# Cross attention over 257 keys: two full key tiles and one key apart, in place of three partial tiles

### What does this kernel compute?

```python
def cross(queries, keys, values):                 # 16 heads of 32
    scores = einsum('bhqd,bhkd->bhqk', q, k) / sqrt(32)
    return einsum('bhqk,bhkd->bhqd', softmax(scores), v)    # heads joined
x = x + cross(layernorm(x), ctx, ctx)             # 32 queries, 257 keys, each sequence
x = x + self_attention(layernorm(x))              # 16 heads, four projections
x = x + moe(layernorm(x))                         # 64 experts, 8 of them per token, and a shared one
```

### What does the change do?

Each sequence's first 256 keys become two key tiles of 128 and the 257th is treated apart. The probabilities are no longer divided by their sums before the transposes. The products with the values take two heads at a time: 64 value features by the 64 queries of two heads, of which the half that pairs a head's values with its own queries is kept, so 16 products stand in place of 48. The accumulated sum of each exponential row lands in column 257 of the probabilities, beside the 257th key's exponential in column 256. GpSimd spreads these two numbers over a grid of heads, and one small product per sequence brings both to token layout. The 257th context row is loaded to all 32 query partitions; GpSimd weighs it and adds it to `x`. Transposing back, dividing by the sums and adding to `x` are done tile by tile within the loop. The values run three turns behind the scores and the transposes one.

```diff
-            V = sb("a_V", [P, 4, 3, D])
-            PR = sb("a_PR", [P, 3, G, SK])
-            PTa = sb("a_PTa", [P, 2, 2, G, P])
-            PTb = sb("a_PTb", [KR, 2, G, P])
-            AT = sb("a_AT", [P, G, T])
+            V = sb("a_V", [P, 4, 2, D])
+            PR = sb("a_PR", [P, 3, G, SK + 1])
+            PT = sb("a_PT", [P, 2, 2, G, P])
+            AT = sb("a_AT", [P, 2, 2 * G, P])
+            VL = sb("a_VL", [P, 2, D])
+            LK = sb("a_LK", [P, D])
+            OT = sb("a_OT", [P, D])
+            place = sb("a_place", [P, G, 4, 2])
+            PL = sb("a_PL", [P, 2, G, 4, 2])
+            fold = sb("a_fold", [P, SQ])
+            rs = sb("a_rs", [P, 2, H])
+            lw = sb("a_lw", [P, 2, H])
             mx = sb("a_mx", [P, 2, G])
             nm = sb("a_nm", [P, 2, G])
-            sm = sb("a_sm", [P, 2, G])
-            rs = sb("a_rs", [P, 2, G])
...
+            LV = 3
+
+            def tile_ending(b, lag):
+
+                return (b - lag) // 4 if b >= lag + 3 and (b - lag) % 4 == 3 and (b - lag) // 4 < TT else None
+
+            def sums(t):
+
+                return ps[:, 7, 256 + 32 * (t % 2):288 + 32 * (t % 2)].rearrange("p (c v) -> p c v", v=2)
+
+            def halved(v, half):
+
+                return v.rearrange("p (c w d) -> p c w d", w=2, d=DH)[:, :, half, :]
...
-                    sp.dma_start(V[0:KC, b % 4, 0:2, :], ctx_v[b, 0:2 * KC, :].rearrange("(k p) d -> p k d", p=KC)).then_inc(v_in[b % 4], 16)
-                    sp.dma_start(V[0:KR, b % 4, 2, :], ctx_v[b, 2 * KC:SK, :]).then_inc(v_in[b % 4], 16)
+                    sp.dma_start(V[:, b % 4, :, :], ctx_v[b]).then_inc(v_in[b % 4], 16)
+
+                def last_row(b):
+
+                    if b >= 8 and b % 4 == 0:
+                        sp.wait_ge(lk_ready, b // 4 - 1)
+                    sp.dma_start(VL[SQ * (b % 4):SQ * (b % 4) + SQ, b // 4 % 2, :], ctx_l[b:b + 1, :].to_broadcast([SQ, D])).then_inc(vl_in[b // 4 % 2], 16)
...
+                    last_row(b)
...
+                pool.wait_ge(ident_ready, 1)
+                for n in range(4 * G):
+                    g, h = n // 4, n % 4
+                    c = h ^ g
+                    if n >= 1:
+                        pool.wait_ge(made, 2 + n)
+                    pool.memset(place[32 * c:32 * c + 32, g, h, :], 1.0).then_inc(made, 1)
+
+                def spread(b):
+
+                    pool.wait_ge(exp_done, 4 * b + 4)
+                    if b >= 2:
+                        pool.wait_ge(sel_done, b - 1)
+                    pool.tensor_tensor(PL[:, b % 2, :, :, :],
+                                       PR[:, b % 3, :, SK - 1:SK + 1].rearrange("p g (o v) -> p g o v", o=1).to_broadcast([P, G, 4, 2]),
+                                       place[:, :, :, :], ALU.mult).then_inc(spread_done, 1)
+
+                def add_last(t):
+
+                    pool.wait_ge(lw_ready, t + 1)
+                    pool.wait_ge(vl_in[t % 2], 64 * (t // 2 + 1))
+                    if t >= 1:
+                        pool.wait_ge(last_added, t)
+                    pool.tensor_tensor(LK[:, :].rearrange("p (c d) -> p c d", c=H), VL[:, t % 2, :].rearrange("p (c d) -> p c d", c=H),
+                                       lw[:, t % 2, :].rearrange("p (c o) -> p c o", o=1).to_broadcast([P, H, DH]),
+                                       ALU.mult).then_inc(lk_ready, 1)
+                    pool.wait_ge(lk_ready, t + 1)
+                    pool.tensor_tensor(X[:, t, :], X[:, t, :], LK[:, :], ALU.add).then_inc(last_added, 1)
+
+                pool.wait_ge(made, 2 + 4 * G)
+                for b in range(B + 5):
+                    if 1 <= b <= B:
+                        spread(b - 1)
+                    t = tile_ending(b, 3)
+                    if t is not None:
+                        add_last(t)
...
-                def column(g, h):
-
-                    c = (g + h) % 4
-                    return slice(32 * c, 32 * c + 32)
 
                 def scores(b):
 
@@ -262,62 +320,73 @@
                             pe.wait_ge(exp_done, 4 * (b - 1) + g + 1)
                         for h in range(4):
                             r = slice(32 * h, 32 * h + 32)
-                            last = pe.matmul(ps[column(g, h), g, 0:SK], XT[r, g, at], K[r, i, g, :], start=True, stop=True,
+                            c = h ^ g
+                            last = pe.matmul(ps[32 * c:32 * c + 32, g, 0:SK], XT[r, g, at], K[r, i, g, :], start=True, stop=True,
                                              skip_group_check=True)
                         if g % 2 == 1:
                             last.then_inc(s_done, 1)
 
                 def turn(b):
 
-                    pe.wait_ge(pr_ready, b + 1)
+                    pe.wait_ge(exp_done, 4 * b + 4)
                     if b >= 1:
-                        pe.wait_ge(pta_ready, b)
-                        pe.wait_ge(ptb_ready, b)
+                        pe.wait_ge(pt_ready, b)
                     for g in range(G):
                         for k in range(2):
-                            pe.transpose(ps[0:KC, 4 + k, g * P:(g + 1) * P], PR[:, b % 3, g, k * KC:(k + 1) * KC], ident[:, :])
-                        last = pe.transpose(ps[0:KR, 6, g * P:(g + 1) * P], PR[:, b % 3, g, 2 * KC:SK], ident[:, :])
+                            last = pe.transpose(ps[:, 4 + k, g * P:(g + 1) * P], PR[:, b % 3, g, k * P:(k + 1) * P], ident[:, :])
                     last.then_inc(t_done, 1)
 
                 def values(b):
 
                     i = b % 4
-                    pe.wait_ge(pta_ready, b + 1)
-                    pe.wait_ge(ptb_ready, b + 1)
-                    pe.wait_ge(v_in[i], 32 * (b // 4) + 32)
-                    if b >= 1:
-                        pe.wait_ge(at_ready, b)
+                    pe.wait_ge(pt_ready, b + 1)
+                    pe.wait_ge(v_in[i], 16 * (b // 4) + 16)
                     for g in range(G):
-                        for k in range(3):
-                            for h in range(4):
-                                r = slice(32 * h, 32 * h + 32)
-                                w = slice(g * P + 32 * h, g * P + 32 * h + 32)
-                                v = V[0:KC, i, k, w] if k < 2 else V[0:KR, i, 2, w]
-                                q = column(g, h)
-                                pt = PTa[0:KC, b % 2, k, g, q] if k < 2 else PTb[:, b % 2, g, q]
-                                last = pe.matmul(ps[r, 7, g * SQ:(g + 1) * SQ], v, pt, start=(k == 0), stop=(k == 2),
-                                                 skip_group_check=True)
+                        for k in range(2):
+                            for m in range(2):
+                                c = 64 * (m ^ (g // 2))
+                                last = pe.matmul(ps[64 * m:64 * m + 64, 7, 64 * g:64 * g + 64],
+                                                 V[:, i, k, g * P + 64 * m:g * P + 64 * m + 64], PT[:, b % 2, k, g, c:c + 64],
+                                                 start=(k == 0), stop=(k == 1), skip_group_check=True)
                     last.then_inc(pv_done, 1)
 
-                def turn_back(t):
-
-                    pe.wait_ge(exp_done, 4 * B)
+                def to_tokens(b):
+
+                    t, j = b // 4, b % 4
+                    pe.wait_ge(spread_done, b + 1)
+                    if b == 0:
+                        pe.wait_ge(fold_made, 1)
+                    pe.matmul(ps[32 * j:32 * j + 32, 7, 256 + 32 * (t % 2):288 + 32 * (t % 2)], fold[:, :],
+                              PL[:, b % 2, :, :, :].rearrange("p g h v -> p (g h v)"), start=True, stop=True,
+                              skip_group_check=True).then_inc(sel_done, 1)
+
+                def turn_back(t, half):
+
                     pe.wait_ge(at_ready, 4 * t + 4)
-                    if t >= 4:
-                        pe.wait_ge(x1_ready, t - 3)
+                    if 2 * t + half >= 1:
+                        pe.wait_ge(back_taken, 2 * t + half)
                     for g in range(G):
-                        last = pe.transpose(ps[:, t % 4, g * P:(g + 1) * P], AT[:, g, t * P:(t + 1) * P], ident[:, :])
+                        last = pe.transpose(ps[:, 6, g * P:(g + 1) * P], AT[:, t % 2, 2 * g + (half ^ (g % 2)), :], ident[:, :])
                     last.then_inc(back_psum, 1)
 
-                for b in range(B + 4):
+                for b in range(B + 6):
                     if b < B:
                         scores(b)
-                    if b >= 4:
-                        values(b - 4)
-                    if 2 <= b <= B + 1:
-                        turn(b - 2)
-                    for t in tiles_back(b):
-                        turn_back(t)
+                    if b > LV:
+                        pe.wait_ge(at_ready, min(b - LV, B))
+                    weighed = tile_ending(b - 1, 2)
+                    if weighed is not None:
+                        pe.wait_ge(lw_ready, weighed + 1)
```

(128 more changed lines are left out.)

### Where does the old version spend its time?

The page is one execution under the profiler, slowest core; times in us unless marked ns, Lnnn a source line. Parts: engine busy times, 40 slices in busy tenths (PEclk is TensorE's granted clock), DMA queues, the critical chain, the costliest instruction groups (busy, mean ns, idle before and its releaser), DMA issues.

```text
span 2494.3 us, 54951 instructions
## 1 busy us (share of the span) xinstructions
PE 2406.8 (96%) x22810; PEld 1959.0 (79%) x22810; DVE 1981.7 (79%) x1894; ACT 1689.3 (68%) x2121; POOL 569.7 (23%) x410
## 2 busy tenths in 40 slices
PE   6779989999999999999999999999999999999998
PEld 4557777778888888888888888888888888888886
DVE  7785667657899899988878989988778878877795
ACT  5553443336888788878777878877667767766784
POOL 0000020002223232332222223322222222212221
PEclk9989999999999999999999999999999999999999
DMA  8760042347999899999988999999888888878894
GB/s 231 217 212 1 3 168 88 112 160 271 360 378 383 325 374 388 384 340 361 343 307 318 386 341 363 371 353 353 285 311 324 322 300 328 324 275 285 328 359 135
DMA packets 129043, 715.08 MB, mean 287 GB/s; under 512 B 15488, under 2 KB 23808, under 8 KB 52928
## 3 DMA queue, kind: packets, MB, share of 16 engines
q1 hardware_dynamic: 103104, 668.06, 69.7%
q0 software_dynamic: 25600, 41.96, 7.9%
HBM read 684.46 MB, written 25.49 MB: 285 GB/s over the span
## 4 chain that ended last, share of the span: by engine, by line
PE 77%; issue 0%; POOL 0%; DVE 0%; ACT 0%; ACTq 0%; POOLq 0%; DVEq 0%
PE ps L1627 14%; PE ps L1629 14%; PE ps L1628 14%; PE ps L1705 7%; PE ps L1707 7%; PE ps L1706 7%; PE ps L1658 5%; PE ps L1677 4%; PE ps L1690 3%; PE ps L1614 1%; PE ps L1668 1%; PE ps L1617 0%; POOL out_rows L1590 0%; POOL out_rows L1588 0%; DVE e_XEl L1541 0%
## 5 line engine op out<-in xcount | busy, mean ns | idle before, releaser
L1519 DVE TENSOR_TENSOR e_WL<-ring,e_WH 128x2048 fp32r<-128x2048 f32 x231 | 528.8, 2289 | 116.9 <-ACT e_WH L1439 114.9
L1519 DVE TENSOR_TENSOR XSl<-ring,XSh 128x2048 fp32r<-128x2048 f32 x229 | 524.1, 2289 | 106.8 <-ACT XSh L1439 104.8
L1439 ACT ACTIVATE e_WH<-ring 128x2048 fp32r<-128x2048 f32 x231 | 442.3, 1915 | 45.6 <-PE ps L1629 27.9
L1439 ACT ACTIVATE XSh<-ring 128x2048 fp32r<-128x2048 f32 x229 | 438.7, 1916 | 47.0 <-PE ps L1629 28.9
L1576 POOL TENSOR_TENSOR e_tick<-e_tick 128x1 f32<-128x1 f32 x126 | 111.9, 888 | 1301.7 <-ACT X L1487 1202.4
L1627 PE MATMUL ps<-e_WH,e_XEh 128*128 128x512 f32 x920 | 361.9, 393 | 0.0
L1629 PE MATMUL ps<-e_WH,e_XEl 128*128 128x512 f32 x920 | 358.6, 390 | 0.0
L1628 PE MATMUL ps<-e_WL,e_XEh 128*128 128x512 f32 x920 | 358.1, 389 | 0.0
L1519 DVE TENSOR_TENSOR e_WL<-e_more,e_WH 128x2048 fp32r<-128x2048 f32 x114 | 260.9, 2289 | 52.0 <-ACT e_WH L1439 51.0
L1627 PE MATMUL ps<-XSh,e_XEh 128*128 128x512 f32 x616 | 243.0, 394 | 4.6 <-DVE e_XEl L1541 4.6
L1629 PE MATMUL ps<-XSh,e_XEl 128*128 128x512 f32 x616 | 240.7, 391 | 0.0
(11 more groups left out here) (243 smaller groups left out, 4602.6 us busy)
## 6 DMA issues: line engine op xcount, KB each, us to landing
ring<-in_experts SPq DMA_DIRECT2D x462, 1024.0 KB
e_more<-in_experts SPq DMA_DIRECT2D x114, 1024.0 KB, 8.3
ring<-in_shared SPq DMA_DIRECT2D x12, 1536.0 KB, 6.2
a_K<-in_ctx_k SPq DMA_DIRECT2D x32, 514.0 KB, 4.9
a_V<-in_ctx_v SPq DMA_DIRECT2D x32, 384.0 KB
a_V<-in_ctx_v SPq DMA_DIRECT2D x32, 130.0 KB
X<-in_x SPq DMA_DIRECT2D x4, 512.0 KB, 5.3
xn_scratch<-ring SPq DMA_DIRECT2D x1, 2048.0 KB, 8.5
```

The source lines that it names most:

```text
L1439: act.activation(halves(nth)[0], unit(i), ACT.Copy).then_inc(hi_done, 1)
L1519: dve.tensor_tensor(l, unit(place(kind, n)), h, ALU.subtract).then_inc(lo_done, 1)
```

### How long did it take before?

| what | value |
|---|---|
| time, median of 3 runs | 2502.98 us (2498.66 to 2503.08) |
| span of the profiled execution | 2494.3 us (its own time beside the span is not recorded) |
| PE busy | 2406.8 us, 96% of the span |
| VectorE (DVE) busy | 1981.7 us, 79% |
| ScalarE (ACT) busy | 1689.3 us, 68% |
| GpSimd (POOL) busy | 569.7 us, 23% |
| granted TensorE clock, mean | 0.988 |

### What was predicted before the run?

It took each step to be bounded by ScalarE at 2.9 us and by loads, 3.6 us with some stalls left. 2503 us minus 39 (31 loop, about 8 tail) gave 2464; predicted 2465 us, range 2450 to 2484.

### What happened to the run time?

Run time went down by 1.7%.

The kernel after takes 2460.3 us (2457.15 to 2461.72, 4 runs) against 2501.0 before: a ratio of 0.9825, 95% interval 0.9808 to 0.9842. The profiled execution's span is 2455.4 us against 2494.3.

What follows compares the result with a forecast made beforehand.

Steps and rivals of the forecast that it cites:

- The stream of instructions: Cross attention: TensorE's load and matmul pairs seem to arrive late beside context loads; half of the issue stalls should go.
- The loads: Cross attention step: 1.09 MB at 300 GB/s would be 3.6 us, between 217 GB/s measured and what full 4 KB rows may give.
- VectorE's relief: Cross attention step: normalising and the small copy, 1.91 us, leave the vector engine; about 0.8 us of per-tile work returns.
- The step of 3.6 us: Cross attention: each step takes 3.6 us with some stalls left; 31 times 1.0 us saved is 31 us.
- bounded by ScalarE and by loads: Cross attention step after the change: limits are ScalarE at 2.9 us and loads at an estimated 3.6 us.
- The tail: After the last exponential: residual adds of eight tiles are spread over the steps, shortening this stretch by about 8 us.
- The way to a slower end: Longer chain through Pool, selecting matmul and transposes stalls TensorE's queue 0.5 us every step: about 2515 us; chance of slower 0.04.
- All later work unchanged: Stages after the cross attention: all move earlier unchanged, adding no gain to the 39 us taken off 2503.

### Why the prediction held, and where its terms were off

The forecast was 2465 us in a range of 2450 to 2484; the kernel takes 2460.3, or 40.7 us less than before. Its sum was 31 us from the loop, 8 from the tail and nothing from later stages; measured were 24.6, 10.1 and 4.0. That the loop's shortfall and the gains elsewhere cancel is luck.

**The main cause.** The loop over 32 sequences fell from 142.7 to 118.1 us since TensorE all but stopped stalling for its instructions. Two parts of the change work together on that. One is the number of instructions: before, the stalls lay some 253 instructions or a multiple of that apart, each block took about 4.2 us to come, and a step had 140 pairs of load and matmul; the change leaves 74. The other is the context loads, whose traffic delays the instructions. In the old kernel with two heads a product, value parts on 96 and 65 partitions kept the transfer engines 90% busy at 227 GB/s; on 128 partitions it was 78% at 262. Two heads a product alone left the old kernel's time as it was (2496.9 against 2498.1 us; loop 137.5): no row of TensorE waits for a load there, but in three steps of 9 to 10.5 us it stalled 3.2 to 4.0 us for instructions, and the granted clock fell to 0.50. Fewer loads alone gave a loop of 134.2; two heads with loads over 128 partitions gave 115.7 and moved the start of self attention from 188.3 to 160.6 us, 27.7 of the change's 34.9. The mean granted clock from 30 to 135 us is 0.93 before and with two heads alone, 1.00 with both and in the new kernel. Loads over 128 partitions with one head a product were tried in the new kernel only, and there the stalls stayed (loop 132.1 us).

**The stream of instructions: right, but half of the story.** The prediction said that TensorE's instructions seem to arrive late beside the context loads and that half of the stalls would go. Issue idle of the matmul rows fell from 34.2 us to 0.7. Undoing only the two-head products in the new kernel brought the stalls back, with a loop of 132.1 us. That this part alone, without better loads, would leave the time as it was, was not foreseen.

**The loads: the rate near, the reason wrong.** The prediction took 300 GB/s because of full 4 KB rows; the loop shows 284. With rows of 2 KB on 128 partitions the new kernel takes 2459.7 us, the same; with rows of 6 KB on 96 partitions the old one stays at 233 GB/s. The partitions that a load covers make the difference, not the rows. Nor do the loads bound the step: in the new kernel each sequence's keys land at least 7.6 us before their first use, and its values 3.5.

**VectorE's relief: little by itself.** The prediction counted 1.91 us less work a step on VectorE. The division taken away alone left the time as it was (2500.0 against 2498.1 us) and moved self attention by 3.0 us, but with TensorE's stalls in place. Without them VectorE set the old kernel's loop of 115.7 us (busy 101.8 of 105 us), and the new kernel's loop, with less work on VectorE, is not shorter (118.1). With the tile work put behind the loop it is 109.4; what the relief is worth by itself no run isolates.

**The step of 3.6 us: too short.** Measured 3.81, so 24.6 us in place of 31. The failing term is "bounded by ScalarE and by loads": turns of 3.1 us alternate with turns of 3.8 to 4.7 us. In one turn of four VectorE's scaling of the maxima waits for GpSimd's additions, 0.7 to 1.2 us in place of 0.17. Without that scaling operation this turn falls from 3.79 to 3.13 us, the loop takes 109.8 us and the kernel 2452.3. The longest turn, which holds VectorE's work on a tile, stays at 4.7 us. What sets it is open: tile work put one turn later did not shorten the loop (118.7 us), and with that work behind the loop one turn of four still takes 4.5.

**The tail: 8 us forecast, 10.1 measured.** It fell from 23.2 to 13.1 us. With all tiles put back behind the loop the new kernel's tail was 37.5 us and its loop 109.4, so spreading costs 8.7 us in the loop and saves 24.4 at the end.

**The way to a slower end did not come.** The prediction feared that TensorE would stall 0.5 us a step behind GpSimd's part of the chain, for about 2515 us; from its own numbers, 2503 and 15.5 more less 8 for the tail, that would have been about 2510. From 30 to 135 us of the new kernel TensorE's rows wait for GpSimd once, for 0.4 us.

**"All later work unchanged": off by 4 us.** Of the 38.9 us between the profiled spans, 2.8 came inside self attention (151.3 to 148.5 us to the first product of the shared expert) and 1.2 behind it. No run isolates why; it stays open.

### What carries over to other kernels?

When a loop's engines are all partly idle, do not drop a cause because removing one part of it gains little: here each of two parts alone was worth 5 to 9 us of the loop, both together 26. Here data that came in time still cost, since their loads delayed the instructions. Count the instructions of a step against the distance between stalls that end at no semaphore, and look at the rate that loads reach per busy share; tiles that fill all 128 partitions mend the latter where longer rows do not. As here, work that is moved to GpSimd can hold up a tiny VectorE operation for as long as it runs, if that operation works in SBUF.

### What was not expected of the hardware?

- TensorE stalled after 126 or 127 pairs of load and matmul or a multiple of that, anywhere in the code, for 0.5 to 2.4 us in the kernel before, and up to 4.0 us with two heads a product, where the loads kept the transfer engines 90% busy.
- At about the end of each stall of 3.2 to 4.0 us the granted clock fell to 0.50, for 6.8 us.
- With value loads into 96 and 65 partitions the transfer engines were 90% busy at 227 GB/s; with loads into 128 partitions 78% busy at 262 GB/s, with rows of 2 and 4 KB alike (283 and 284 GB/s in the new kernel).
- A VectorE operation on 128 by 2 numbers took 0.71 to 1.23 us beside GpSimd in place of 0.17; a reduce from PSUM kept its 0.69.
